# Low-rank factors loaded with repeated rows and split earlier, in a four-layer residual kernel

## What was changed

The tables of the factors B are prepared with their 16 rows repeated eight times. All 128 rows of a batch are loaded straight into `lora_b`, one DMA of 512 KB for each batch, and split in place, batch by batch: ScalarE writes the high part over the first 64 rows and that of the last 64 rows to `lora_h`, and VectorE writes the remainder over the last 64 rows. In layer 0 the factors of layer 3 come first (tiles 3 to 6) and are stored as `kept_b`, then those of layer 1 (tiles 11 to 14). In layer 2 the stored ones are reloaded on SyncE's queue in four pieces. The stores in the second group follow the same order, and VectorE's loop over the tiles has the same addition as ScalarE's. The ones of W2 are added at tiles 1, 2, 5, 6, 9, 10, 13, 14 instead of 1, 2, 4, 5, 7, 8, 10, 11.

```diff
@@ -30,9 +30,9 @@
 
 AHEAD = 2
 
-COPIES = STACK
-
-W2_AT = [1 + 3 * o // 2 for o in range(OT)]
+LORA_B_FROM = (3, 11)
+
+W2_AT = [1 + 4 * (o // 2) + o % 2 for o in range(OT)]
 FIRST_UNIT = (0, OWN, OWN + PRODUCTS, 2 * OWN + PRODUCTS)
 LORA_SCALE = {1: 2.0, 3: 1.0}
 
@@ -179,7 +179,8 @@
 
         kept_hi = [nc.dram_tensor(f"kept_hi{n}", [PRODUCTS, P, UNIT], F32, kind="Internal").ap() for n in range(2)]
         kept_lo = [nc.dram_tensor(f"kept_lo{n}", [PRODUCTS, P, UNIT], F32, kind="Internal").ap() for n in range(2)]
-        kept_b = nc.dram_tensor("kept_b", [2 * QUAD * RANK, D], F32, kind="Internal").ap()
+
+        kept_b = nc.dram_tensor("kept_b", [P, QUAD * D], F32, kind="Internal").ap()
 
         kept_w2 = nc.dram_tensor("kept_w2", [OT, P, UNIT], F32, kind="Internal").ap()
 
...
@@ -319,18 +322,32 @@
                 slot_free(u)
                 sp.dma_start(raw_slot(u) if src.dtype == F32 else raw_slot(u).bitcast(src.dtype), src).then_inc(raw_loaded[u % RAW], 16)
 
-            def load_lora(g, layer, a_table, b_table):
-                rows = rows_of(g, 1 + layer // 2, a_table.shape[0])
+            def load_lora_a(g, layer, table):
+                rows = rows_of(g, 1 + layer // 2, table.shape[0])
                 n = shared_layer(g, layer)
                 if n:
 
                     sp.wait_ge(lora_ready, n)
-                    sp.wait_ge(lora_added, 4 * OT // 2 * n)
                 for b in range(QUAD):
-                    sp.dma_start(lora_a_raw[:, b * KT * RANK:(b + 1) * KT * RANK], pick(a_table, rows[b])).then_inc(
+                    sp.dma_start(lora_a_raw[:, b * KT * RANK:(b + 1) * KT * RANK], pick(table, rows[b])).then_inc(
                         lora_loaded, 16)
-                    sp.dma_start(lora_b_raw[b * RANK:(b + 1) * RANK, 0:D], pick(b_table, rows[b])).then_inc(
-                        lora_loaded, 16)
+
+            def load_lora_b(g, layer, table):
+                rows = rows_of(g, 1 + layer // 2, table.shape[0])
+                if layer == 1:
+
+                    sp.wait_ge(lora_b_kept, 16 * QUAD * (g + 1))
+                elif g:
+
+                    sp.wait_ge(lora_added, 4 * HT * 2 * g)
+                for b in range(QUAD):
+                    sp.dma_start(lora_b_raw[:, b * D:(b + 1) * D], pick(table, rows[b])).then_inc(lora_b_loaded, 16)
+
+            def reload_lora_b(g, b):
+
+                sp.wait_ge(lora_added, 4 * HT * (2 * g + 1))
+                sp.dma_start(lora_b[:, b * D:(b + 1) * D].bitcast(F32), kept_b[:, b * D:(b + 1) * D]).then_inc(
+                    lora_b_ready, 16)
 
             def load_own(g, i, rows):
                 j, o, b = 1 - i // (OWN // 2), i % (OWN // 2) // PAIR, i % PAIR
@@ -388,8 +405,12 @@
                     if i == RAW - 2 and g == 0:
                         for o in range(OT):
                             sp.dma_start(val_tile(o, 0), x[o, :, :]).then_inc(x_loaded[o], 16)
+                    if i == RAW + 2:
+                        load_lora_b(g, 3, lb3)
                     if i == OWN // 2 - 4:
-                        load_lora(g, 1, a1, lb1)
+                        load_lora_a(g, 1, a1)
+                    if i == OWN // 2 + OT:
+                        load_lora_b(g, 1, lb1)
                 for i in range(PRODUCTS):
                     load_shared(g, 1, i, w1)
                     if g and i >= RAW - HI:
@@ -399,7 +420,9 @@
                     if g and i < RAW - HI:
                         load_shared_hi(g, 1, PRODUCTS - (RAW - HI) + i)
                     if i == OWN // 2 - 4:
-                        load_lora(g, 3, a3, lb3)
+                        load_lora_a(g, 3, a3)
+                    if i % HT == 0 and OT <= i < OT + QUAD * HT:
+                        reload_lora_b(g, (i - OT) // HT)
                 for i in range(PRODUCTS):
                     load_shared(g, 3, i, w3)
                     if g and i >= RAW - HI:
@@ -447,26 +470,19 @@
                     pool.wait_ge(summed_weights, len(SUMMED) * g + SUMMED.index(("S4", 0)) + 1)
                 pool.dma_start(aux_slot(w % AUX), kept_w2[o, :, :]).then_inc(w2_loaded[w % AUX], 16)
 
-            def keep_lora(g, layer):
-                pool.wait_ge(lora_b_split, shared_layer(g, layer) + 1)
-                pool.dma_start(kept_b[:, :], lora_h[:, :].bitcast(F32)).then_inc(lora_b_kept, 16)
-
-            def copy_lora(g, layer):
-
-                pool.wait_ge(lora_b_kept, 16 * (shared_layer(g, layer) + 1))
-                for q in range(2 * COPIES):
-                    h = q // COPIES
-                    src = kept_b[h * QUAD * RANK:(h + 1) * QUAD * RANK, :].rearrange("(b r) n -> r b n", b=QUAD)
-                    dst = lora_b[q * RANK:(q + 1) * RANK, :].bitcast(F32).rearrange("r (b n) -> r b n", b=QUAD)
-                    pool.dma_start(dst, src).then_inc(lora_b_ready, 16)
+            def keep_lora_b(g, b):
+                n = 2 * QUAD * g + b + 1
+                pool.wait_ge(lora_b_top, n)
+                pool.wait_ge(lora_b_lo, n)
+                if g:
+
+                    pool.wait_ge(lora_b_ready, 16 * QUAD * g)
+                pool.dma_start(kept_b[:, b * D:(b + 1) * D], lora_b[:, b * D:(b + 1) * D].bitcast(F32)).then_inc(
+                    lora_b_kept, 16)
 
             def masked_weights(g, first):
                 for w in range(first, TILES):
                     load_w2(g, w)
-                    if w == TILES - 3:
-                        keep_lora(g, 3)
-                    if w == TILES - 2:
-                        copy_lora(g, 3)
 
             def keep_w2(o):
                 pool.wait_ge(w2_plus, o + 1)
@@ -505,10 +521,12 @@
                 load_plain_w2(o)
             for o in range(OT):
                 keep_w2(o)
+
+                for b in range(QUAD):
+                    if o + 1 < OT and W2_AT[o] <= LORA_B_FROM[0] + b < W2_AT[o + 1]:
+                        keep_lora_b(0, b)
                 if o + AUX < OT:
                     load_plain_w2(o + AUX)
-            keep_lora(0, 1)
-            copy_lora(0, 1)
             for i in range(PRODUCTS):
                 if i == AT["A22", 1]:
                     for s in range(AUX):
...
@@ -643,19 +661,25 @@
 
             def lora_a_part(g, layer):
                 n = shared_layer(g, layer)
-                act_e.wait_ge(lora_loaded, 16 * QUAD * 2 * (n + 1))
+                act_e.wait_ge(lora_loaded, 16 * QUAD * (n + 1))
                 copy(lora_a[:, :].rearrange("p (k h r) -> p k h r", h=2, r=RANK)[:, :, 0, :],
                      lora_a_raw[:, :].rearrange("p (k r) -> p k r", r=RANK)).then_inc(lora_a_hi, 1)
 
-            def lora_b_part(g, layer):
-
-                copy(lora_h[0:P // 2, :], lora_b_raw[0:P // 2, 0:D], LORA_SCALE[layer]).then_inc(lora_b_hi, 1)
+            def lora_b_part(g, layer, b):
+                n = 2 * QUAD * g + (QUAD if layer == 1 else 0) + b
+                cols = slice(b * D, (b + 1) * D)
+                act_e.wait_ge(lora_b_loaded, 16 * (n - b + QUAD))
+                if n:
+
+                    act_e.wait_ge(lora_b_lo, n)
+                copy(lora_h[P // 2:P, :], lora_b_raw[P // 2:P, cols], LORA_SCALE[layer]).then_inc(lora_b_hi, 1)
+                copy(lora_b[0:P // 2, cols], lora_b_raw[0:P // 2, cols], LORA_SCALE[layer]).then_inc(lora_b_top, 1)
 
             def product_hi(g, layer, j):
                 n = 2 * shared_layer(g, layer) + 1 - j
                 act_e.wait_ge(h_summed, n + 1)
 
-                act_e.wait_ge(lora_b_ready, 16 * 2 * COPIES * (shared_layer(g, layer) + 1))
+                act_e.wait_ge(lora_b_lo, 2 * QUAD * (g + 1))
                 b = bank_sets(layer)[1]
                 for q in (0, 2):
                     last = copy(lora_h[q * ROWS:(q + 1) * ROWS, j * N:(j + 1) * N], b[1 - j][0:ROWS, :])
@@ -683,7 +707,10 @@
                         next_hi(TILES - HT + t)
                     if t == LORA_FROM:
                         lora_a_part(g, layer + 1)
-                        lora_b_part(g, layer + 1)
+                    if layer == 0:
+                        for l, first in zip((3, 1), LORA_B_FROM):
+                            if first <= t < first + QUAD:
+                                lora_b_part(g, l, t - first)
                 if layer == 2:
                     masked_drain(g, TILES - 1)
                 result_hi(g, layer, TILES - 1)
@@ -953,11 +980,13 @@
                 tt(a[:, :, 1, :], lora_a_raw[:, :].rearrange("p (k r) -> p k r", r=RANK), a[:, :, 0, :].bitcast(F32),
                    ALU.subtract).then_inc(lora_ready, 1)
 
-            def lora_b_part(g, layer):
-                dve.wait_ge(lora_b_hi, shared_layer(g, layer) + 1)
+            def lora_b_part(g, layer, b):
+                n = 2 * QUAD * g + (QUAD if layer == 1 else 0) + b
+                cols = slice(b * D, (b + 1) * D)
+                dve.wait_ge(lora_b_hi, n + 1)
                 nc.vector.scalar_tensor_tensor(
-                    lora_h[P // 2:P, :], lora_b_raw[0:P // 2, 0:D], LORA_SCALE[layer],
```

(21 more changed lines are left out.)

## The computation

```python
w = L0_cond_weight[itok_B_3_7]                       # own weights of each batch
x = x + einsum('bsi,boi->bso', x, w)
h = einsum('bti,bir->btr', x, A1[itok_B_0_23])       # rank 16
x = x + einsum('bti,oi->bto', x, W1) + b1 + einsum('btr,bro->bto', h, B1[itok_B_0_23]) * 2.0
sign = 2 * mask - 1                                  # 8 masks of 1024 x 1024, int32
x = x + einsum('bsi,oi->bso', x, W2) + b2 + einsum('bsi,bio->bso', x, sign) * coeff[:, None, None]
h = einsum('bsd,brd->bsr', x, A3[itok_B_6_15])       # rank 16
x = x + einsum('bsd,od->bso', x, W3) + b3 + einsum('bsr,bor->bso', h, B3[itok_B_6_15])
```

## Baseline

| | |
|---|---|
| profiled execution, its own time | 808.8 us |
| its span | 807.0 us |
| TensorE matmuls busy | 732.8 us (91%) |
| VectorE busy | 518.8 us (64%) |
| ScalarE busy | 404.2 us (50%) |
| mean DMA rate | 251 GB/s, 202.22 MB |
| queue of GpSimd | 77.69 MB, 30.7% of 16 engines' span |
| queue of SyncE | 123.23 MB, 45.5% |
| TensorE waiting for VectorE's low parts (`w_lo`, split line) | 43.8 us in 6 waits, the longest 18.5 us |
| TensorE waiting for VectorE's low parts at the start of the kernel | 11.5 us, once |
| TensorE waiting for a product of the low-rank path (`lora_h`) | 7.9 us, once |
| TensorE waiting for a reload of `w_hi` | 7.8 us, once |
| reload `w_hi<-kept_hi` from issue to landing | 4.6 us median |
| copies `lora_b<-kept_b` from issue to landing | 4.7 / 13.5 / 23.1 us, least, median, most |

### One profiled run, no edit

One profiled execution on the slowest core, in us unless ns is written; L12 is line 12 of the kernel. 1 busy time (PEld: TensorE's weight loads), 2 busy tenths in 40 slices (PEclk: granted clock), 3 DMA queues, 4 the chain that ended last, 5 costly groups with the idle time before them and its releaser, 6 DMA issues.

```text
span 807.0 us, 12029 instructions
## 1 busy us (share of the span) xinstructions
PE 732.8 (91%) x4800; PEld 674.7 (84%) x4800; DVE 518.8 (64%) x586; ACT 404.2 (50%) x511; POOL 104.6 (13%) x201
## 2 busy tenths in 40 slices
PE   4999996999999945999999998699999999099998
PEld 4999985888999945888899998588889999098886
DVE  5676858948889825994848674372388996156112
ACT  6554544445789824645335452333458996053210
POOL 4011221121001021131430020000000102000010
PEclk9999998999999977999999999799999999689999
DMA  9998999696588795969998579735547889853633
GB/s 320 329 340 293 326 164 406 227 349 251 200 290 283 269 160 205 362 218 399 376 379 297 182 212 189 307 107 207 185 131 253 299 284 218 197 209 132 230 108 131
DMA packets 63531, 202.22 MB, mean 251 GB/s; under 512 B 7778, under 2 KB 14946, under 8 KB 63474
## 3 DMA queue, kind: packets, MB, share of 16 engines
q1 hardware_dynamic: 40722, 123.23, 45.5%
q0 software_dynamic: 22176, 77.69, 30.7%
q10 hardware_dynamic: 576, 0.52, 0.2%
HBM read 157.37 MB, written 44.04 MB: 250 GB/s over the span
## 4 chain that ended last, share of the span: by engine, by line
PE 62%; DMA 22%; DVE 9%; SPq 3%; issue 3%; POOL 1%; ACT 0%; DVEq 0%
PE bank L1135 19%; PE bank L1136 19%; PE bank L1137 19%; DMA aux<-kept_w 8%; DMA w_lo_f<-w_dram 4%; DMA kept_w<-aux 4%; DVE w_lo L809 3%; DVE w_lo_f L856 3%; PE bank L1200 3%; DMA w_hi<-kept_hi 2%; PE bank L1207 2%; DMA kept_b<-lora_h 1%; DMA w_lo_f<-mask_dram 1%; DMA aux<-w_dram 1%; POOL lora_b L461 1%
## 5 line engine op out<-in xcount | busy, mean ns | idle before, releaser
L1135 PE MATMUL bank<-act,w_hi 128*128 128x256 f32 (+1 forms) x1472 | 471.0, 320 | 63.2 <-DVE w_lo L809 43.8
L1136 PE MATMUL bank<-act,w_hi 128*128 128x256 f32 (+1 forms) x1472 | 469.3, 319 | 0.0
L1137 PE MATMUL bank<-act,w_lo 128*128 128x256 f32 (+1 forms) x1472 | 468.7, 318 | 0.0
L1135 PEld LDWEIGHTS bank<-act,w_hi 128*128 128x128 f32 x1472 | 285.6, 194 | 81.3 <-DVE w_lo L809 45.0
L1137 PEld LDWEIGHTS bank<-act,w_lo 128*128 128x128 f32 x1472 | 285.1, 194 | 18.2
L1136 PEld LDWEIGHTS bank<-act,w_hi 128*128 128x128 f32 x1472 | 285.7, 194 | 16.3
L549 ACT ACTIVATE w_hi<-w_lo_f 128x1024 fp32r<-128x1024 f32 (+1 forms) x149 | 155.3, 1047 | 139.2 <-DVE w_lo_f L856 51.2
L809 DVE TENSOR_TENSOR w_lo<-w_lo_f,w_hi 128x1024 fp32r<-128x1024 f32 x147 | 179.1, 1222 | 63.5 <-ACT w_hi L549 63.3
L856 DVE SCALAR_TENSOR_TENSOR w_lo_f<-w_lo_f,coeff_sb,aux 128x1024 f32<-128x1024 f32 x64 | 82.0, 1282 | 76.6 <-DMA aux<-kept_w 50.1
L546 ACT ACTIVATE val<-bank,bias 128x512 f32<-128x512 f32 x96 | 64.4, 682 | 100.5 <-PE bank L1137 100.5
L549 ACT ACTIVATE act<-val 128x512 fp32r<-128x512 f32 (+1 forms) x120 | 70.7, 599 | 65.2 <-DVE val L871 35.7
(11 more groups left out here) (42 smaller groups left out, 268.2 us busy)
## 6 DMA issues: line engine op xcount, KB each, us to landing
w_lo_f<-w_dram SPq DMA_DIRECT2D x91, 512.0 KB, 6.6
w_lo_f<-mask_dram SPq DMA_DIRECT2D x64, 512.0 KB, 4.6
aux<-kept_w POOLq DMA_DIRECT2D x32, 512.0 KB, 5.4
kept_hi<-w_hi POOLq DMA_DIRECT2D x28, 512.0 KB, 7.0
kept_lo<-w_lo POOLq DMA_DIRECT2D x28, 512.0 KB, 8.6
w_lo<-kept_lo SPq DMA_DIRECT2D x28, 512.0 KB, 3.9
w_hi<-kept_hi SPq DMA_DIRECT2D x28, 512.0 KB, 4.6
lora_b<-kept_b POOLq DMA_DIRECT2D x32, 256.0 KB, 13.5
```

The source lines that it names most:

```text
L1135: nc.tensor.matmul(dst, lhs_hi, moving_hi, start=start, stop=False, skip_group_check=more)
L1136: nc.tensor.matmul(dst, lhs_hi, moving_lo, start=False, stop=False, skip_group_check=more)
L1137: return nc.tensor.matmul(dst, lhs_lo, moving_hi, start=False, stop=stop, skip_group_check=more)
```

## Measured

New time over old: 0.9203, so faster.

The kernel after takes 744.01 us (median of four, 740.61 to 745.75) against 808.43 us of the kernel before: ratio 0.9203, 95% interval 0.9164 to 0.9242. That is 64 us less. The forecast was 754 us within 744 to 771, so the median stands on the very lower edge of the range, and the mean of the four runs, 743.6 us, just outside it.

A forecast was written before the change was run, and what follows sets the result against it. The prediction took TensorE to be bound by what it waits for where the change acts. From 808.6 us it took 56.7 for idles and 2.5 for the clock, and added 5 for new waits: about 754 us, between 744 and 771.

The forecast's parts named there:

- Main cause: Eight factor copies on GpSimd's queue delay the next W2 load, landing after 22.53 us; removing all 32 saves 56.7 us.
- four idles: TensorE idles at both first shared layers (7.9, 9.7 us) and in both masked layers (19.2, 19.9 us); all should go.
- The clock: Clock granted at 0.67 and 0.81 in the stalled stretches stays high after the change, saving another 2 to 3 us.
- New waits: First layer: eight more pairs of ScalarE and VectorE passes and 4 MB more DMA cost TensorE 3 to 6 us.
- The way to end slower: First-layer weight loads fall behind, late W2 holds up shared-layer sums, masked stalls return; some 812 us, chance of slower 0.03.

## Afterwards

### Why the prediction was right or wrong

- **Main cause, right in kind.** The kernel before copied the low-rank factors into `lora_b` by DMAs that wrote 16 partitions each, issued on GpSimd's queue ahead of a load of W2. The forecast was that these copies made four idles of TensorE of 7.9, 19.2, 9.7 and 19.9 us, 56.7 in all, and that all four would go. They went: TensorE's waits without that at the start fell from 59.5 to 2.1 us. It is shown from the other side as well. Writing the same copies to 64 partitions, nothing else changed, took 27.1 us off the kernel before. In the masked layers, issuing the narrow copies after the last W2 load instead of ahead of it took 24.4 us off. Both together took off some 53 us of the 64.4 us of the whole change.
- **Two causes, not told apart.** The forecast named the queue's order, the time that GpSimd takes to issue the copies and the late load of W2 behind them. That 16 partitions make a copy slow, and everything beside it, it did not say, nor that GpSimd waits for the store; it only named 128 partitions for what replaces them. It was lucky that the change removes both causes at once, so the four idles could be priced without telling them apart. Width (16 partitions) and place (the copies and the wait for the store ahead of the last W2 load) are of about equal weight, as those three numbers show, each known to some 6 to 8 us. With the copies in the old place the last load of W2 was issued 9.4 us late, behind a wait for the store and eight issues, and landed 22.5 us later. Four wide reloads of the same 2 MB put back in that very place of the kernel after left the time at 743.9 us. So the bytes ahead of that load cost nothing that shows, once they go to all 128 partitions and wait for no store.
- **The clock, undersized.** This is the step that failed most: 2 to 3 us were forecast for the clock staying high, and it gave 9.0 us, the fall of TensorE's busy time from 732.8 to 723.8 us for the same 4800 matmuls. The forecast named only the two stalled stretches of the masked layers, with a granted clock of 0.67 and 0.81. It left out the two idles at the first shared layers, where the clock was 0.94 and 0.77, and the matmuls behind each idle. After the idle before the low-rank product of the first group, the chain of the kernel before reads (start us, us, what):

```profile
141.12 0.43 PE bank L1135
141.55 0.43 PE bank L1136
```

  The same step takes 0.23 us in the kernel after. The granted clock of the kernel before was 0.50, the lower of the two levels (1.2 of 2.4 GHz), in 138 to 142 us and 0.76 in the next 4 us; around the other idles it was as low (stretch, length, busy time of TensorE, its weight loads, VectorE, ScalarE and GpSimd, granted clock, DMA's busy share, GB/s):

```profile
138.00:142.00 4.00, 2.10 (x7) 1.91 (x8) 3.92 (x5) 3.26 (x4) 0.00 (x0) 0.50 1.03 422
142.00:146.00 4.00, 4.00 (x15) 3.19 (x15) 4.00 (x6) 1.25 (x2) 0.00 (x0) 0.76 0.65 265
...
511.00:515.00 4.00, 3.60 (x9) 2.86 (x10) 1.49 (x2) 0.31 (x1) 0.00 (x0) 0.50 1.03 410
...
707.00:711.00 4.00, 4.00 (x22) 4.00 (x22) 2.69 (x3) 1.92 (x4) 0.00 (x0) 0.56 0.00 0
```

  The masked layers' long waits were also broken by short bursts of work, some of it at the lower clock (0.79 in 285 to 293 us). An estimate from such stretches of 4 us, busy time times the share of clock that is missing, gives 2.0 us behind the first of the four idles, 2.8 in and behind the second, 2.4 around the third and 2.7 behind the fourth. That is 9.9 us before, against 1.3 us after (64 to 72 us), and 4.4 of the 9.9 lie at the two idles that the forecast left out. The Trainium skill, "TensorE: Matmul & The Clock Gate", Part 1, says of these levels that "K is binary": of every eight pulses of the clock, K are let through, four or eight. The steps of 0.43 and 0.23 us agree.
- **New waits, oversized.** This is the second step that failed: 3 to 6 us of new waits in the first layer were forecast, 5 in the sum, and there were 2.1 us in the whole kernel. Of these 1.9 us ended at 65.65 us, with a clock of 0.73 to 0.84 in the 8 us from 64 us on. The layer and the engine were right: VectorE, busy 18.25 of the 20 us from 40 to 60, ends the wait. The stretch was not. The forecast argued from the second half of the layer, 76 to 102 us, where VectorE had been busy 22.78 of 26 us. There VectorE is now busy 20.87 us, and TensorE has no wait at all. The forecast also counted ScalarE's passes too low: ScalarE makes two for each of VectorE's, sixteen in the layer instead of eight, and its busy time rose by 28.4 us against VectorE's 13.8. No wait of TensorE's is put down to it. Smaller waits that went with the change (1.1 us between 60 and 76 us, 0.4 between 76 and 102, 1.4 between 265 and 285) had been left out.
- **The sum.** The forecast gained 56.7 + 2.5 - 5 = 54.2 us, and the two profiled spans lie 66.0 us apart. The clock gave 6.5 us more than forecast, the new waits 2.9 us and the small waits 2.9 us more, and the wait at the start took back 0.4 us: together 11.9 us. The medians lie 64.4 us apart, 1.6 less than the profiled spans, and so the forecast of 754 us missed 744.0 by 10. All three errors went the same way, and the range left just those 10 us below the forecast.
- **The way to end slower** (loads fall behind in a first layer with more DMA) did not happen: DMA rose to 372 GB/s in the first 60 us, from 330, and TensorE was busy 48.10 us of them against 48.47.
- **The ones of W2 over 14 tiles.** No separate price had been forecast, and none can be told from the runs: the kernel after with these additions back at the old tiles took 745.95 us, with overlapping intervals.

### What to carry to other kernels

Look at GB/s beside DMA's busy share. Here a full share at a third to under a half of the rate (129 to 189 GB/s against 407) came from copies that landed on 16 partitions each. They slowed everybody's transfers, so moving them elsewhere moved part of the stall along (24.4 us gained, with a new wait of 9.9 us); the same move with copies to 64 partitions gained some 53 us. Prepare replicated small operands in memory so that they load over all partitions: 512 KB landed in 7.0 us, where a copy of 256 KB took 13.5. Keep waits for a store to land out of a queue that also feeds the critical stage; wide transfers put back in the same place cost nothing that shows in the time. When a stall is priced, add the matmuls behind it that run at the lower clock: here 9.0 us on 57.0 us of idle time.

### What was not expected of the hardware

- One core's DMA moved 129 to 189 GB/s with its engines fully busy while 256 KB copies wrote 16 partitions each, 249 to 262 GB/s when the same bytes went to 64 partitions, and 407 GB/s beside none. Loads of weights issued beside the narrow copies took 21.5 us instead of a median of 6.6, and 14.3 us beside the copies to 64 partitions.
- The effects of width and place added up within the noise (27.1 and 24.4 us alone, some 53 together), although both act on the same wait in the masked layers. With the copies widened in the masked layers alone only 9.5 us were gained, so some 17.5 of the 27.1 us of width were earned ahead of the first shared layers.
- Repeated runs of one kernel lay some 9 to 10 us apart before and in between (803.79 to 812.40 us for the kernel before on one chip, 774.53 and 784.44 with the copies to 64 partitions, 748.79 to 758.28 with these copies and their later place together), and 5 us apart for the kernel after (740.61 to 745.75). Why is open.
